# Attention with undivided exponentials: the weighted sum is divided instead, and the experts' down product is split in two number formats

## The diff under test

The exponentials are no longer scaled before they are turned. The factor 16384 enters as a term added to the negated maximum, so each exponential comes out 16384 times as large. Turn and upper half now follow the exponentials in the same step. Sums, reciprocals and a turned copy of the reciprocals are made once per group; the accumulated weighted sum is multiplied by them in place before it is split. Weighted sums and the work behind them move one step forward. The context's row pieces become single chunks, 20 pieces per batch in place of 14, with `raw` at 361 columns in place of 512. Apart from attention, the larger part of each expert's down product, f32 before, becomes three matmuls on float16 and bfloat16 parts; ScalarE and VectorE make those parts.

```diff
-KSTRIDE = 368
+KSTRIDE = 362
-        PV[_o + 2 * _g + 4] = (_j, _g, 0, 6)
-        PV[_o + 2 * _g + 5] = (_j, _g, 6, 12)
+        PV[_o + 2 * _g + 3] = (_j, _g, 0, 6)
+        PV[_o + 2 * _g + 4] = (_j, _g, 6, 12)
...
-PIECES = CT_PIECES + KC // 2
+PIECES = CT_PIECES + KC
...
 # ScalarE
-            def normalise(i, s):
-
-                sc.wait_ge(s_inv, i * STEPS + s + 1)
-                m = tile_subs(s)
-                for k in range(m):
-                    ins = nc.scalar.activation(probs[:, k, 0:KQ], probs[:, k, 0:KQ], ACT.Copy, scale=row_inv[:, k:k + 1])
-                ins.then_inc(s_norm, 1)
...
-                    if s == 0 and not first:
-                        normalise(i - 1, STEPS - 1)
-                    elif 0 < s <= STEPS:
-                        normalise(i, s - 1)
...
                             nc.scalar.activation(probs[:, k, 0:KQ], scores[:, k], ACT.Exp, bias=neg_max[:, k:k + 1], scale=1.0,
-                                                 accum_out=part_sum[:, k:k + 1]).then_inc(s_exp, 1)
+                                                 accum_out=part_sum[:, s % TILES, k:k + 1]).then_inc(s_exp, 1)
+                    for f in fills[1:2]:
+                        fill_hi(f)
+                    if s < STEPS:
+                        probs_high(i, s)
...
-                                sc.wait_ge(s_accfull, (i + at) * 2 * NG * DC + (j * NG + g) * DC + c + 1)
-                                nc.scalar.activation(ut_hi[:, c, g * 256:g * 256 + w], acc[:, c, 0:w], ACT.Copy,
-                                                     scale=1.0 / PSCALE).then_inc(s_uhi, 1)
+                                sc.wait_ge(s_uscale, (i + at) * 2 * NG * DC + (j * NG + g) * DC + c + 1)
+                                nc.scalar.activation(ut_hi[:, c, g * 256:g * 256 + w], acc[:, c, 0:w], ACT.Copy).then_inc(s_uhi, 1)
...
+            def hidden_high(e, k2):
+                sc.wait_ge(s_hid, e + 1)
+                nc.scalar.activation(hida_hi[:, k2], hid[:, k2, 0], ACT.Copy).then_inc(s_hhi, 1)
...
 # VectorE
-                for g in range(1, KG):
-                    ins = nc.vector.tensor_copy(quarter(neg_max, g, m), quarter(neg_max, 0, m))
+                for g in range(KG):
+                    ins = nc.vector.tensor_scalar(quarter(neg_max, g, m), quarter(both_max, 0, m), LOG_PSCALE, None, ALU.add)
...
+                nc.vector.transpose(inv_t[:, 0:m], row_inv[:, 0:m].unsqueeze(2).to_broadcast([128, m, QB])).then_inc(s_invt, 1)
+
+            def scaled(i, j, g):
+
+                n, w = (2 * i + j) * NG + g, group_width(g)
+                dve.wait_ge(s_invt, n + 1)
+                for c in range(DC):
+                    dve.wait_ge(s_accfull, n * DC + c + 1)
+                    nc.vector.tensor_tensor(acc[:, c, 0:w], acc[:, c, 0:w], inv_t[:].rearrange("p k q -> p (k q)")[:, 0:w],
+                                            ALU.mult).then_inc(s_uscale, 1)
+
+            def weighted_low(i, j, g):
+
+                n, w = (2 * i + j) * NG + g, group_width(g)
+                for c in range(DC):
+                    dve.wait_ge(s_uhi, n * DC + c + 1)
+                    cols = slice(g * 256, g * 256 + w)
+                    nc.vector.tensor_tensor(ut_lo[:, c, cols], acc[:, c, 0:w], ut_hi[:, c, cols], ALU.subtract).then_inc(s_accfree, 1)
 
             def turn_over(i, s):
 
                 m = tile_subs(s)
-                dve.wait_ge(s_norm, i * STEPS + s + 1)
+                dve.wait_ge(s_exp, i * (STEPS * SUBS - SUBS) + subs_before(s) + m)
...
                     if s < STEPS:
-                        for h in range(tile_subs(s) // 2):
-                            dve.wait_ge(s_scores, i * 2 * HALVES + halves_before(s) + h + 1)
-                            nc.vector.tensor_reduce(part_max[:, 2 * h:2 * h + 2], scores[:, 2 * h:2 * h + 2], AX.X, ALU.max, negate=True).then_inc(s_part, 1)
-                    if s == 0 and not first:
-                        turn_over(i - 1, STEPS - 1)
-                    elif 0 < s <= STEPS:
-                        turn_over(i, s - 1)
+                        largest_half(i, s, 0)
+                    for at, a in events_at(s, first):
+                        if a in UT_LOW:
+                            weighted_low(i + at, *UT_LOW[a])
                     if s < STEPS:
+                        if tile_subs(s) > 2:
+                            largest_half(i, s, 1)
                         largest(i, s)
...
+                    for at, a in events_at(s, first):
+                        if a in SUM_AT:
+                            sums(i + at, *SUM_AT[a])
                     if s < STEPS:
-                        sums(i, s)
+                        turn_over(i, s)
                     for at, a in events_at(s, first):
                         if a in PV and PV[a][3] == KC:
...
+                            scaled(i + at, *PV[a][0:2])
...
 # TensorE
             def down(e, k, guard):
-                pe.wait_ge(s_hid, e + 1)
+                pe.wait_ge(s_wdlo, e + 1)
+                pe.wait_ge(s_hlo, e + 1)
...
-                    nc.tensor.matmul(dst[:, h * D:(h + 1) * D], hid[:, k2, 0, slots], wd[:, k, 0], start=True, stop=False)
+                    products(dst[:, h * D:(h + 1) * D], [(hida_hi[:, k2, slots], hida_lo[:, k2, slots], wda_hi[:, k % NH], wda_lo[:, k % NH])],
+                             last=False)
```

More of the change, by code:

```diff
@@ L17 @@
+import math
 from contextlib import ExitStack
@@ L49 @@
 QSCALE = float(HD) ** -0.5
-PSCALE = 16384.0
+LOG_PSCALE = math.log(16384.0)
 F16MAX = 65504.0
@@ L100, in group_width @@
     return sum(tile_rows(t) for t in GROUPS[g])
+GSUBS = max(group_width(g) for g in range(NG)) // QB
 AHEAD = 3
@@ L138 @@
     for _g in range(4):
-        PV[_o + 2 * _g + 4] = (_j, _g, 0, 6)
-        PV[_o + 2 * _g + 5] = (_j, _g, 6, 12)
+        PV[_o + 2 * _g + 3] = (_j, _g, 0, 6)
+        PV[_o + 2 * _g + 4] = (_j, _g, 6, 12)
     for _n in range(3):
[L142 to L145, removed]
+        PV[_o + 11 + _n] = (_j, 4, 4 * _n, 4 * _n + 4)
+    PV[_o + 14] = (_j, 5, 0, 6)
+    PV[_o + 15] = (_j, 5, 6, 12)
+Y_STEP = {16: 0, 29: 1}
 ALL_STEPS = STEPS + 5
-ROUTE_AT = {0: 17, 1: 30}
+ROUTE_AT = {0: 16, 1: 29}
+SUM_AT = {}
+UT_LOW = {}
+for _a, (_j, _g, _c0, _c1) in PV.items():
+    if _c0 == 0:
+        SUM_AT[_a] = (_j, _g)
+    if _c1 == KC:
+        UT_LOW[_a + 1] = (_j, _g)
 ROUTE_STAGES = 12
@@ L193 @@
 CT_PIECES = DC * KG
-PIECES = CT_PIECES + KC // 2
-PIECE_LOADS = [1] * CT_PIECES + [KG] * (KC // 2 - 1) + [2 * KG]
+PIECES = CT_PIECES + KC
+PIECE_LOADS = [1] * CT_PIECES + [KG] * KC
+assert PIECES % 2 == 0
 PARITY_LOADS = [sum(PIECE_LOADS[n::2]) for n in range(2)]
@@ L204 @@
 for _k in range(PIECES):
[L205 to L209, removed]
+    PIECE_AT[0].setdefault(15 + _k // 2, []).append(_k)
+    PIECE_AT[1].setdefault(1 + _k if _k < CT_PIECES else 9 + (_k - CT_PIECES) // 2, []).append(_k)
 SCALE_AT = {at + 1: j for j, at in ROUTE_AT.items()}
@@ L295, in gated_cross_attention_moe @@
         c_lo = sb(attn, "c_lo", [128, 2, KC, D], BF16)
-        raw = sb(attn, "raw", [128, 2, 2 * D])
+        raw = sb(attn, "raw", [128, 2, KQ])
         part_max = sb(attn, "part_max", [128, SUBS])
@@ L299, in gated_cross_attention_moe @@
         neg_max = sb(attn, "neg_max", [128, SUBS])
[L300 to L303, removed]
+        both_max = sb(attn, "both_max", [128, SUBS])
+        part_sum = sb(attn, "part_sum", [128, TILES, SUBS])
+        two_sum = sb(attn, "two_sum", [128, GSUBS])
+        row_sum = sb(attn, "row_sum", [128, GSUBS])
+        row_inv = sb(attn, "row_inv", [128, GSUBS])
+        inv_t = sb(attn, "inv_t", [128, GSUBS, QB])
         setup = ExitStack()
@@ L339, in gated_cross_attention_moe @@
         wd = sb(ffn, "wd", [FA, NW, 2, D])
+        wda_hi = sb(ffn, "wda_hi", [FA, NH, D], F16)
+        wda_lo = sb(ffn, "wda_lo", [FA, NH, D], BF16)
         xe = sb(ffn, "xe", [SP_, UN, SC, D + 1 + UN])
@@ L344, in gated_cross_attention_moe @@
         hid = sb(ffn, "hid", [FA, 2, 2, CAP])
+        hida_hi = sb(ffn, "hida_hi", [FA, 2, CAP], F16)
+        hida_lo = sb(ffn, "hida_lo", [FA, 2, CAP], BF16)
         NO = 4
@@ L357, in gated_cross_attention_moe @@
         s_scores, s_exp, s_tsum, s_qsum, s_rec, s_inv = (sem(n) for n in ("s_scores", "s_exp", "s_tsum", "s_qsum", "s_rec", "s_inv"))
-        s_norm, s_turn, s_phi, s_plo = sem("s_norm"), sem("s_turn"), sem("s_phi"), sem("s_plo")
+        s_invt, s_turn, s_phi, s_plo = sem("s_invt"), sem("s_turn"), sem("s_phi"), sem("s_plo")
+        s_uscale = sem("s_uscale")
         s_accfull, s_uhi, s_accfree = sem("s_accfull"), sem("s_uhi"), sem("s_accfree")
@@ L380, in gated_cross_attention_moe @@
         s_xe = [sem(f"s_xe{n}") for n in range(UN)]
-        s_guhi, s_gulo = sem("s_guhi"), sem("s_gulo")
+        s_guhi, s_gulo, s_wdhi, s_wdlo = sem("s_guhi"), sem("s_gulo"), sem("s_wdhi"), sem("s_wdlo")
         s_xt, s_xhi, s_xlo = sem("s_xt"), sem("s_xhi"), sem("s_xlo")
```

(84 more changed lines are left out.)

## The program it belongs to

```python
q = (layernorm(x) @ Wq).reshape(8, 100, 16, 128) / sqrt(128)
k, v = (ctx @ Wk), (ctx @ Wv)              # ctx: 8 x 1444 x 256
attn = softmax(einsum('bqhd,bkhd->bhqk', q, k), axis=-1)
x = x + tanh(g_xattn) * (einsum('bhqk,bkhd->bqhd', attn, v).reshape(8, 100, 2048) @ Wo)
...
# 64 experts, 150 slots each, top 6 of 64 per token
eo = einsum('ecf,edf->ecd', silu(buf @ w_gate) * (buf @ w_up), w_down)
x = x + tanh(g_ffn) * (scatter_add(weights * eo) + shared_expert)
```

## Where the time went without the edit

| | before |
|---|---|
| median of 3 runs | 1591.47 us |
| lowest, highest | 1589.92, 1593.09 us |
| the profiled execution: time, span | 1588.29, 1586.7 us |
| busy TensorE, VectorE, ScalarE, GpSimd | 82%, 56%, 51%, 47% |
| chain that ended last: TensorE, ScalarE, VectorE, GpSimd, issue, DMA | 33%, 17%, 14%, 12%, 10%, 6% |
| mean granted clock of TensorE | 0.934 |

### One profiled run, no edit

One profiled execution on the slowest core, in us unless ns is written; L12 is line 12 of the kernel. 1 busy time (PEld: TensorE's weight loads), 2 busy tenths in 40 slices (PEclk: granted clock), 3 DMA queues, 4 the chain that ended last, 5 costly groups with the idle time before them and its releaser, 6 DMA issues.

```text
span 1586.7 us, 43648 instructions
## 1 busy us (share of the span) xinstructions
PE 1303.5 (82%) x16912; PEld 953.3 (60%) x16912; DVE 881.6 (56%) x2380; ACT 807.8 (51%) x1924; POOL 746.3 (47%) x557
## 2 busy tenths in 40 slices
PE   7700997998798799869879987987897789999992
PEld 6500665776576577647656865765575566656661
DVE  5600666566755666755567566566655434545441
ACT  3400665556546555644556564555555325666651
POOL 3400344435354454435443544544443434778874
PEclk8855999999999999989999999999999999999996
DMA  6599100001010111101001110110100056999994
GB/s 204 159 243 66 41 27 25 21 25 40 16 39 27 35 35 26 41 16 43 21 28 30 38 36 27 35 28 27 39 24 23 21 153 140 220 226 229 226 207 86
DMA packets 131540, 118.55 MB, mean 75 GB/s; under 512 B 44333, under 2 KB 121361, under 8 KB 131361
## 3 DMA queue, kind: packets, MB, share of 16 engines
q1 hardware_dynamic: 84027, 84.21, 19.2%
q10 hardware_dynamic: 31638, 15.09, 6.9%
q0 software_dynamic: 15696, 16.74, 6.2%
HBM read 83.35 MB, written 32.62 MB: 73 GB/s over the span
## 4 chain that ended last, share of the span: by engine, by line
PE 33%; ACT 17%; DVE 14%; POOL 12%; issue 10%; DMA 6%; ACTq 5%; SPq 1%; POOLq 0%; DVEq 0%
PE ps L1180 14%; POOL pt_lo L584 11%; PE ps L1278 11%; ACT probs L770 9%; DVE pt L1028 5%; ACT pt_hi L746 5%; DMA moe_sum<-eo,xe 5%; DVE neg_max L1005 3%; PE ps L1421 3%; PE ps L1420 2%; ACTq L723 2%; ACTq L724 2%; ACTq L727 1%; ACT ut_hi L778 1%; DVE two_max L1000 1%
## 5 line engine op out<-in xcount | busy, mean ns | idle before, releaser
L584 POOL TENSOR_TENSOR pt_lo<-pt,pt_hi 128x1536 bf16<-128x1536 f32 (+1 forms) x104 | 311.5, 2995 | 662.4 <-ACT pt_hi L746 662.4
L770 ACT ACTIVATE probs<-ps,neg_max 128x361 f32<-128x361 f32 x400 | 219.5, 561 | 399.9 <-DVE neg_max L1005 399.9
L1278 PE MATMUL ps<-ct_hi,q_hi 128*32 128x361 f16 x3200 | 278.2, 336 | 99.1 <-ACT probs L770 91.8
L1180 PE MATMUL ps<-pt_hi,c_hi 128*128 128x256 f16 (+1 forms) x1152 | 320.6, 278 | 13.6 <-DVE ut_lo L1066 13.2
L1180 PE MATMUL ps<-pt_lo,c_hi 128*128 128x256 bf16 (+1 forms) x1152 | 319.9, 278 | 0.0
L1180 PE MATMUL ps<-pt_hi,c_lo 128*128 128x256 f16 (+1 forms) x1152 | 319.8, 278 | 0.0
L735 ACT ACTIVATE probs<-probs,row_inv 128x361 f32<-128x361 f32 x400 | 207.2, 606 | 143.3 <-issue 79.3
L1028 DVE STREAM_TRANSPOSE pt<-probs 128x1536 f32<-128x1536 f32 (+1 forms) x104 | 178.3, 1715 | 178.6 <-POOL pt_lo L584 99.0
L1278 PE MATMUL ps<-ct_lo,q_hi 128*32 128x361 bf16 x3200 | 276.3, 334 | 0.0
L1278 PE MATMUL ps<-ct_hi,q_lo 128*32 128x361 f16 x3200 | 275.8, 333 | 0.0
L669 POOL DMA_INDIRECT moe_sum<-eo,xe x128 | 193.3, 1510 | 66.4 <-issue 33.1
(11 more groups left out here) (163 smaller groups left out, 2430.7 us busy)
## 6 DMA issues: line engine op xcount, KB each, us to landing
wgu<-in_egu_t SPq DMA_DIRECT2D x64, 352.0 KB
raw<-in_ctx_cols SPq DMA_DIRECT2D x64, 180.5 KB, 2.3
raw<-in_ctx_rows SPq DMA_DIRECT2D x160, 64.0 KB, 1.8
xe<-xn_rows SPq DMA_DIRECT2D x64, 150.6 KB
xn_rows<-row ACTq DMA_DIRECT2D x1, 9600.0 KB
wd<-in_ed_t SPq DMA_DIRECT2D x64, 88.0 KB
wd<-in_ed_t SPq DMA_DIRECT2D x64, 64.0 KB
xn_rows<-row ACTq DMA_DIRECT2D x1, 2400.0 KB
```

Of the source, the lines that this page charges most:

```text
L584: nc.gpsimd.tensor_tensor(pt_lo[g % 2][:, :, off:off + m], pt[:, :, 0:m], pt_hi[g % 2][:, :, off:off + m], ALU.subtract).then_inc(s_plo, 1)
L770: nc.scalar.activation(probs[:, k, 0:KQ], scores[:, k], ACT.Exp, bias=neg_max[:, k:k + 1], scale=1.0, accum_out=part_sum[:, k:k + 1]).then ...
L1180: ins = nc.tensor.matmul(dst, l, r, start=first and n == 0, stop=last and n == len(steps) - 1)
L1278: ins = nc.tensor.matmul(scores[g * QB:(g + 1) * QB, k], l, r[:, g, 0:KQ], start=n == 0, stop=n == len(steps) - 1, tile_position=(0, g * QB))
```

## Forecast, written ahead of the run

The prediction took a VectorE-ScalarE loop to pace attention, with TensorE the bound after the change. 1591 us less 115 (attention) and 5 (experts) gave about 1471; likeliest 1470, range 1415 to 1535 us.

## Measured

The kernel now needs 3.5% more time.

The changed kernel takes 1654.81 us (median of 10 runs, 1636.05 to 1659.7) against 1597.48 us for the kernel before in 10 runs: the ratio is 1.0347, with a 95% interval of 1.0304 to 1.039. It is slower by 3.5%, where 1470 us was forecast. The profiled execution took 1658.14 us, with a span of 1656.5 us and a mean granted clock of 0.915.

What follows compares the result with a forecast made beforehand.

Steps and rivals of the forecast that it cites:

- The loop through VectorE and ScalarE: Attention: exponentials, sums, reciprocals, scaling, turn and last maxima set the pace, about 11.5 us a tile; TensorE waits for the exponentials.
- 115 had been forecast: Attention: us saved, out of at most some 155 from 1.5 us of TensorE idle at each of 104 tiles.
- The tiles of the steady 300 us: Attention stretch before the change: about 26 tiles at 11.5 us each, counted from 26 waits of exponentials for maxima.
- The last maxima: Attention loop: the maxima's last steps before the next exponentials, put at 1.1 us a tile after the change.
- the loop needs 7.7 to 9.6 us: Attention per tile: exponentials about 3, turn 1.8, reductions 1.8, maxima 1.1, near 7.7; 1.9 more where weighted sums end.
- the stretch that the loop was read from: Attention timeline before the change: exponentials end at 700.5 us, the next start at 708.11.
- TensorE becomes the bound: Attention: the loop's mean falls below the 10 us that TensorE is busy per tile.
- accumulators freed too late: Attention: VectorE waits before scaling sums, next maxima come late, TensorE waits; 12.1 us a tile, about 1650 us; slower 0.07.
- The split down product of the experts: Expert stage: three half-precision products replace one 394 ns f32 product, twice per expert; 5 us saved, DMA near its limit.

## Looking back

### Why the prediction was wrong

The forecast was 1470 us, and the kernel took 1654.81 us. The main cause: the new order puts VectorE's last steps of the maxima, which join the four groups' maxima of a tile on four numbers per partition, beside GpSimd's 3 us subtraction, and they stand still until it ends. The steps grew from 0.94 to 3.33 us a tile (97.9 to 346.7 us over 104 tiles), in the loop that sets the pace. With those steps' small tiles moved to PSUM at the price of two small copies, and the order left alone, they shrank to 129.6 us and the kernel took 1486.95 us, 168 us less than the change as made. The subtraction is not the only one that holds them: by the ends, some 170 of the 250 us of standing belong to it, and some 75 to GpSimd's splitting of the context (estimates from the trace of the changed kernel).

- *The loop through VectorE and ScalarE sets the pace, and the change takes the scaling and most sums out of it.* Right. ScalarE fell from 807.8 to 646.5 us busy, and with the collision away attention's last turn came at 1145.8 us, 105.7 us sooner than the 1251.5 of the kernel before (1307.8 with the change as made); 115 had been forecast. The tiles of the steady 300 us were counted a little low: 28 turns, not 26, start from 700 to 1000 us, so TensorE's idle time there is 1.4 us a tile rather than 1.5.
- *The last maxima cost 1.1 us a tile, so the loop needs 7.7 to 9.6 us.* This is the step that failed. The 1.1 us was read off instructions that ran behind the turn, when GpSimd's subtraction had just ended. The change took this shelter away: the turn now goes first, ScalarE's half follows, and GpSimd's subtraction runs as the next maxima come. Measured: 3.33 us. The price of an instruction was carried to a place with another neighbour. The warning stood in the stretch that the loop was read from: four copies of the reciprocals took 2.15 us beside GpSimd's subtraction (one of them 1.63 us, ending at 703.08, the subtraction at 703.06) and 0.68 us one tile later, away from it. So the sums and reciprocals that the prediction let last until 703.3 us held a collision of the same kind.

```profile
701.11 2.15 DVE L1019 TENSOR_SCALAR row_inv<-row_sum 32x4 f32<-32x4 f32 x4
701.41 1.65 POOL L584 TENSOR_TENSOR pt_lo<-pt,pt_hi 128x768 bf16<-128x768 f32 x1 [12.33 <-ACT pt_hi L746]
...
711.11 0.68 DVE L1019 TENSOR_SCALAR row_inv<-row_sum 32x4 f32<-32x4 f32 x4
```

- *TensorE becomes the bound.* Not in the change as made: 247.44 us busy in a steady 300, less than the 259.64 before. With the small tiles in PSUM it had 278.84 of 300 at a granted clock of 0.99.
- *Slower would come from accumulators freed too late, with about 1650 us.* The time was met by chance, the cause was not. TensorE's wait for them did grow, from 14.3 to 62.8 us, but it was still 56.2 us in the kernel that took 1486.95 us. Moving the subtraction that frees them into the step before did not shorten that wait (69.8 us), and the kernel took 1652.69 us.
- *The split down product of the experts saves 5 us.* It saved nothing: with one f32 product (two records of 394 ns each) replaced by three half-precision ones, it took 237.5 us before and 238.8 after from the first to the last of the down products that both kernels share. TensorE's busy time in the stage did fall, from 227.76 to 218.56 us of 230, but the DMA share stayed high, 0.92 before and 0.91 after, and ScalarE stood 53.5 us waiting for expert weights in place of 36.2. No run took this part of the change alone, so what holds the stage is not shown.

The placement of the tiles is not a gain in itself: in the kernel before it made the time 1630.7 us against 1588.15, with three small copies added. And it is GpSimd's instruction that holds the steps: with the subtraction cut into six, VectorE's own untouched, the first of the steps fell from 1044 to 434 ns on average and the kernel took 1614.68 us.

The Trainium skill, "SBUF — State Buffer", section "Who interferes with whom", states that a VectorE instruction with two SBUF inputs and a GpSimd instruction that reads SBUF exclude each other, as does one in a mode that uses both of its ports, and that the loser waits for the whole of the other. The traces here agree: at 736.00 us the first of the steps (`two_max`), with two SBUF inputs, ended 0.01 us after GpSimd's subtraction, while VectorE's subtraction that frees an accumulator, with one input in PSUM, took its usual 0.42 us beside it.

One part stays open. From attention's last turn to the first expert product the change took 13.6 us more in the profiled execution; the shared expert's down products, which run in that stretch, averaged 541 ns, against 382 ns before and 383 ns with the small tiles in PSUM. From 1366 to 1389 us the granted clock was 0.50, the lower of its two levels (1.2 GHz), with TensorE busy 22.42 of the 23 us; half of that, some 11 us, would be the price, as an estimate. From 1360 to 1365 us, before it fell, TensorE was busy 2.57 us. In the kernel before it was busy 2.89 us from 1300 to 1305, and the clock stayed at 1.00 behind that. Why it fell in one and not in the other stays open.

### What to carry to other kernels

Before an instruction is moved, ask what the other engines run at the new place: VectorE's small SBUF-to-SBUF steps and GpSimd's long ones should not meet, and an order that looks like a needless wait may be what keeps them apart. A tiny instruction whose duration jumps from 0.16 to over 1 us was waiting here, though the trace shows it as busy; compare its end with the ends on GpSimd, in the trace of the kernel before too. One input kept in PSUM is a way out that costs copies (0.41 us a tile for the three added to the kernel before); cutting GpSimd's instruction into pieces gave back only 40 of the 168 us.

### What the runs showed of the hardware

- A VectorE step on 64x4 numbers (64x2 at 8 of 104 tiles) took 155 ns at the least, 1216 at the median and 4269 at the most in the changed kernel. Its work is nearly the same each time; 65 of the 66 that took over 0.3 us ended with a GpSimd instruction.
- Reductions from PSUM (897 ns on average), the turn from SBUF to SBUF (median 1778 ns, at most 1781, though 78 of its 104 ran in part beside GpSimd in the kernel before) and subtractions with one PSUM input (418 ns) were not lengthened; small steps with two SBUF inputs and small SBUF-to-SBUF additions or copies were (a copy of the maximum took up to 3.80 us).
- With GpSimd's subtraction in six pieces back to back, 374 of the 385 VectorE steps over 0.3 us got in at the end of one GpSimd instruction. Eleven did not: one was held for 4.15 us, through all six.
